# A DLRM tower with CIN layers: the two halves of the batch take the top layers in turn, layer by layer

**Profiler page.** One profiled execution on the slowest core, in us unless ns is written; L12 is line 12 of the kernel. 1 busy time (PEld: TensorE's weight loads), 2 busy tenths in 40 slices (PEclk: granted clock), 3 DMA queues, 4 the chain that ended last, 5 costly groups with the idle time before them and its releaser, 6 DMA issues.

```text
span 2081.2 us, 27440 instructions
## 1 busy us (share of the span) xinstructions
PE 2039.7 (98%) x6876; PEld 1295.8 (62%) x6876; DVE 1985.7 (95%) x915; ACT 1698.3 (82%) x4942; POOL 1417.0 (68%) x832
## 2 busy tenths in 40 slices
PE   4999999999999999999999999999999999999998
PEld 1566666666666666666666666666666666666654
DVE  3999999999999999999999999999999999999991
ACT  2788888888888888888888888888888888888883
POOL 5676777777777777777777777767777777775430
PEclk9999999999999999999999999999999999999999
DMA  7788788788787787788788788888787787887840
GB/s 216 195 219 219 202 219 219 197 222 218 204 221 215 201 218 216 210 217 215 206 215 215 212 217 215 205 216 214 212 216 214 209 215 209 214 219 207 207 122 0
DMA packets 124049, 426.66 MB, mean 205 GB/s; under 512 B 25554, under 2 KB 25938, under 8 KB 115715
## 3 DMA queue, kind: packets, MB, share of 16 engines
q1 hardware_dynamic: 92562, 322.24, 53.1%
q0 software_dynamic: 31472, 104.25, 24.8%
HBM read 195.97 MB, written 12.60 MB: 100 GB/s over the span
## 4 chain that ended last, share of the span: by engine, by line
DVE 38%; PE 19%; issue 19%; DMA 13%; ACT 5%; SPq 4%; DVEq 1%; POOL 1%; ACTq 0%; POOLq 0%
DVE z L500 26%; PE ps L691 13%; DMA rot<-field_rows 10%; DVE z_low L461 6%; DVE z L452 4%; PE ps L669 4%; SPq L229 4%; ACT z_high L596 3%; DVE leftover L437 1%; ACT ps L564 1%; DMA z_parts<-leftover 1%; DMA fields<-field_rows 1%; PE ps L782 1%; DMA x_turned<-x 0%; PE ps L682 0%
## 5 line engine op out<-in xcount | busy, mean ns | idle before, releaser
L342 POOL TENSOR_TENSOR z_low<-z,z_high 128x2048 fp32r<-128x2048 f32 x128 | 593.3, 4635 | 268.4 <-ACT z_high L596 260.5
L596 ACT ACTIVATE z_high<-z 128x2048 fp32r<-128x2048 f32 x320 | 612.5, 1914 | 167.8 <-DVE z L500 167.7
L564 ACT ACTIVATE ps<-ps,b_sb 128x64 f32<-128x64 f32 x2048 | 599.9, 322 | 11.7 <-PE ps L691 7.1
L307 POOL DMA_INDIRECT gathered<-in_table,row_no x256 | 513.0, 2004 | 72.5 <-issue 65.2
L564 ACT ACTIVATION_READ_ACCUMULATOR ps<-ps,b_sb 128x1 f32 x2048 | 496.8, 243 | 0.0
L461 DVE TENSOR_TENSOR z_low<-z,z_high 128x2048 fp32r<-128x2048 f32 x192 | 468.2, 2438 | 14.7 <-ACT z_high L596 11.2
L669 PE MATMUL ps<-z,w_sb 128*128 128x512 f32 x1024 | 463.2, 595 | 6.7 <-ACT ps L564 4.4
L691 PE MATMUL ps<-z,w_sb 128*128 128x512 f32 x1024 | 462.1, 594 | 1.5 <-DVE z L500 1.5
L691 PE MATMUL ps<-z_high,w_high 128*128 128x512 f32 x1280 | 428.5, 456 | 0.0
L691 PE MATMUL ps<-z_low,w_high 128*128 128x512 f32 x1280 | 352.4, 397 | 2.6 <-POOL z_low L342 2.6
L691 PE MATMUL ps<-z_high,w_low 128*128 128x512 f32 x1280 | 350.1, 395 | 0.0
(11 more groups left out here) (55 smaller groups left out, 1319.4 us busy)
## 6 DMA issues: line engine op xcount, KB each, us to landing
rot<-field_rows SPq DMA_DIRECT2D x256, 512.0 KB, 6.5
x_arr<-x SPq DMA_DIRECT2D x128, 512.0 KB, 3.6
x_turned<-x SPq DMA_DIRECT2D x256, 256.0 KB, 4.4
zs<-z POOLq DMA_DIRECT2D x64, 1024.0 KB, 10.8
fields<-field_rows SPq DMA_DIRECT2D x63, 512.0 KB, 5.4
leftover<-field_rows SPq DMA_DIRECT2D x64, 256.0 KB, 7.1
z_parts<-leftover POOLq DMA_DIRECT2D x63, 256.0 KB, 6.9
field_rows<-gathered POOLq DMA_DIRECT2D x62, 128.0 KB, 3.9
```

Source lines behind the costliest of these rows:

```text
L307: pool.indirect_dma_start(gathered[:, j * D:(j + 1) * D], None, table, bass.IndirectOffsetOnAxis(ap=row_no[:, part, n:n + 1], axis=0)).the ...
L342: pool.tensor_tensor(z2_low[:, LOW_SLOT[p], :, :], z[:, SLOT2[p], :, :], z2_high[:, HIGH_SLOT[p], :, :].bitcast(F32), op=ALU.subtract).the ...
L564: last = act.activation(ps[rows, half, at:at + D], ps[rows, half, at:at + D], ACT.Relu, bias=bias[rows, :], accum_out=sums[rows, e:e + 1])
L596: act.activation(z2_high[:, HIGH_SLOT[p], :, :], z[:, SLOT2[p], :, :], ACT.Copy).then_inc(high_ready, 1)
```

**Old kernel.**

- median of 3 runs: 2079.21 us
- profiled execution, its own time: 2082.92 us
- its span in the profile: 2081.2 us
- TensorE busy (matmuls): 2039.7 us, 98%
- VectorE busy: 1985.7 us, 95%
- ScalarE busy: 1698.3 us, 82%
- GpSimd busy: 1417.0 us, 68%
- last chunk's matmuls end, top layers begin: about 2043 us
- last ScalarE instruction ends (`y_sb`, second half): 2079.57 us

**Reference program.**

```python
# B=1024 rows, 32 embeddings of 64 values each, gathered from 32 tables
e = stack([tbl_f[ids[:, f]] for f in range(32)], axis=1)            # (1024, 32, 64)

def _cin_layer(h, h0, W, b):
    Wr = W.reshape(W.shape[0], h.shape[1], h0.shape[1])
    return relu(einsum('bhd,bmd,ohm->bod', h, h0, Wr) + b[None, :, None])

x1 = _cin_layer(e, e, W1, b1)                                        # 128 outputs
next_hidden, direct1 = x1[:, :64], x1[:, 64:]
direct2 = _cin_layer(next_hidden, e, W2, b2)                         # 128 outputs
z = sum(concatenate([direct1, direct2], axis=1), axis=-1)            # (1024, 192)
h = concatenate([z, dense_ctx], axis=1)                              # (1024, 208)
h = maximum(h @ W_top1 + b_top1, 0.0)                                # 208 -> 512
h = maximum(h @ W_top2 + b_top2, 0.0)                                # 512 -> 256
y = h @ W_top3                                                       # 256 -> 1
```

**Modification.** The second half of the batch gets four banks of its own for the top layers, those of `ps2`. TensorE issues layer 1 of both halves, then layer 2 of both, then layer 3 of both, and ScalarE takes its activations in the same order. The matmuls and activations themselves are the same in number and shape. The wait of the second half for `y_ready` is gone; its wait for `kept2` (the last chunk's sums) stays.

```diff
-TOP_STEPS = 7
+TOP1_STEPS, TOP2_STEPS = 8, 4
...
-        top_banks = [ps1[:, 0, :], ps1[:, 1, :], rot_ps[:, 0, :], rot_ps[:, 1, :]]
+
+        top_banks = [[ps1[:, 0, :], ps1[:, 1, :], rot_ps[:, 0, :], rot_ps[:, 1, :]],
+                     [ps2[0][:, 0, :], ps2[0][:, 1, :], ps2[1][:, 0, :], ps2[1][:, 1, :]]]
...
+            sum2(LOOPS, 1)
             for half in range(2):
                 cols = slice(half * HALF, (half + 1) * HALF)
-                if half == 0:
-                    sum2(LOOPS, 1)
                 for m in range(4):
-                    act.wait_ge(top_mm, TOP_STEPS * half + m + 1)
-                    act.activation(h1[:, m, cols], top_banks[m], ACT.Relu,
+                    act.wait_ge(top_mm, 4 * half + m + 1)
+                    act.activation(h1[:, m, cols], top_banks[half][m], ACT.Relu,
                                    bias=bt1_sb[:, m:m + 1]).then_inc(h1_ready, 1)
+            for half in range(2):
+                cols = slice(half * HALF, (half + 1) * HALF)
                 for m in range(2):
-                    act.wait_ge(top_mm, TOP_STEPS * half + 4 + m + 1)
-                    act.activation(h2[:, m, cols], top_banks[m], ACT.Relu,
+                    act.wait_ge(top_mm, TOP1_STEPS + 2 * half + m + 1)
+                    act.activation(h2[:, m, cols], top_banks[half][m], ACT.Relu,
                                    bias=bt2_sb[:, m:m + 1]).then_inc(h2_ready, 1)
-                act.wait_ge(top_mm, TOP_STEPS * (half + 1))
-                act.activation(y_sb[:, cols], top_banks[2][0:1, :], ACT.Copy).then_inc(y_ready, 1)
+            for half in range(2):
+                cols = slice(half * HALF, (half + 1) * HALF)
+                act.wait_ge(top_mm, TOP1_STEPS + TOP2_STEPS + half + 1)
+                act.activation(y_sb[:, cols], top_banks[half][2][0:1, :], ACT.Copy).then_inc(y_ready, 1)
...
+            pe.wait_ge(kept1, CH)
             for half in range(2):
                 cols = slice(half * HALF, (half + 1) * HALF)
-                pe.wait_ge(kept1, CH)
                 pe.wait_ge(kept2, CH - 1 if half == 0 else CH)
                 for m in range(4):
-                    if half:
-
-                        pe.wait_ge(y_ready, 1)
-                    pe.matmul(top_banks[m], wt1a_sb[:, m * P:(m + 1) * P], feat_a[:, cols], start=True, stop=False)
-                    pe.matmul(top_banks[m], wt1b_sb[:, m * P:(m + 1) * P], feat_b[:, cols], start=False,
+                    pe.matmul(top_banks[half][m], wt1a_sb[:, m * P:(m + 1) * P], feat_a[:, cols],
+                              start=True, stop=False)
+                    pe.matmul(top_banks[half][m], wt1b_sb[:, m * P:(m + 1) * P], feat_b[:, cols], start=False,
                               stop=True).then_inc(top_mm, 1)
+            for half in range(2):
+                cols = slice(half * HALF, (half + 1) * HALF)
                 pe.wait_ge(h1_ready, 4 * (half + 1))
                 for m in range(2):
                     for kt in range(4):
-                        last = pe.matmul(top_banks[m], wt2_sb[:, kt, m * P:(m + 1) * P], h1[:, kt, cols],
+                        last = pe.matmul(top_banks[half][m], wt2_sb[:, kt, m * P:(m + 1) * P], h1[:, kt, cols],
                                          start=(kt == 0), stop=(kt == 3))
                     last.then_inc(top_mm, 1)
+            for half in range(2):
+                cols = slice(half * HALF, (half + 1) * HALF)
                 pe.wait_ge(h2_ready, 2 * (half + 1))
                 for kt in range(2):
-                    last = pe.matmul(top_banks[2][0:1, :], wt3_sb[:, kt:kt + 1], h2[:, kt, cols],
+                    last = pe.matmul(top_banks[half][2][0:1, :], wt3_sb[:, kt:kt + 1], h2[:, kt, cols],
                                      start=(kt == 0), stop=(kt == 1))
                 last.then_inc(top_mm, 1)
```

**After the run.** New time over old: 0.9978, so close to no change.

With the change the kernel takes 2076.01 us (median of 10 runs, 2072.89 to 2079.09), before it 2079.3 us (median of 10 runs, 2078.14 to 2084.16). The ratio is 0.9978, with a 95% interval of 0.9969 to 0.9986: faster, by 0.22%. On 2079.3 us the interval is a gain of 2.9 to 6.4 us; the medians alone stand 3.3 us apart. The profiled execution was the slowest of the ten: 2079.09 us, with a span of 2077.4 us.

The account below looks back on a forecast made before the run. The prediction took TensorE to bound the 36 us tail, the only part affected. Removing five stops, 4.7 us, from 2079.2 us gave 2074.5 us, with work, final copy, store and chunks unchanged; the range was 2072.8 to 2079.3 us.

Parts of the forecast that it names:

- All five stops: TensorE idle in the tail, twice ahead of layer 2, twice ahead of layer 3, once ahead of second half's layer 1; 4.0 us.
- The place called tightest: Layer 3 of the second half: four records of 0.43 us (1.7 us) were to cover an activation of 0.69 us.
- The wait for the last chunk's sums: Ahead of second half's layer 1: sums written at 2048.20 us, TensorE arriving at about 2049.8, so no stop.
- The price of a stop: At TensorE's hand-overs between tail layers: 0.94 us each, 0.78 of idle and 0.16 of pipeline drain; five make 4.7 us.
- 0.16 us of drain: TensorE pipeline drain at the turn to layer 2, counted in each stop on top of 0.78 us of idle.
- within 0.3% of before: Whole kernel: time changes by no more than 0.3% either way, given a chance of 0.91.
- the time up to the tail, 2043 us, stays: Chunks ahead of the tail: no instruction changes there, so their 2043 us should stay.
- The feared way to a slower kernel: Tail gives nothing back, main loop falls more often at 2084.16 us or slightly above: 2085 us; slower by over 0.3%: 0.02.

**Why the prediction was right, and where it was off.**

**The main cause.** The kernel is faster because TensorE no longer stands still between dependent top layers. Before, it stopped five times, with 0.77 to 0.78 us of idle each, while ScalarE finished the activation that the next matmul needed. With the two halves taking each layer in turn, the other half's matmuls fill that time, and the tail, the stretch from the first top-layer matmul to the end of the last output copy, fell from 36.67 to 31.78 us, 4.89 us: 3.89 us of it are those idle times, and the other 1.00 us went from TensorE's busy time there, which is what the engine lost in stopping and starting again. The measured ratio of times, 0.9978 (0.9969 to 0.9986), is a gain of 2.9 to 6.4 us and holds that number.

**All five stops go, and no new one comes.** That was the forecast, and the trace after has no idle in the tail. The place called tightest, the second half's layer 3, was given four records (1.7 us) to hide an activation of 0.69 us, and had 0.92 us to spare. The wait for the last chunk's sums, said to be over before TensorE arrives, was over 1.57 us before.

**The price of a stop.** The prediction added 0.16 us of drain to the 0.78 us of idle and came to 0.94 us a stop, 4.7 us in all. The measured 4.89 us is 0.98 a stop. What was left out is small: the sixteen layer-2 records took 7.13 us after a stop and 7.03 us where layer 1 or the other half's layer 2 ran straight into them, which adds 0.2 us for the two layers 2 and brings the sum to 4.9 us. Four layer-3 records took 1.88 us in both cases. The 0.98 us is an average and not the price of every stop. With the new banks but the old order the stop ahead of the second half's layer 1 was gone, and the tail was only 0.81 us shorter (36.67 to 35.86 us). The first records behind a layer 3, whose weights have one column, came late without a stop too: six records took 2.77 us from start to start (2061.89 to 2064.66), where 0.43 us each makes 2.58. A layer 2 right behind a layer 3 took the same 7.13 us without a stop. In the Trainium skill, the page "TensorE: Matmul & The Clock Gate", section "Step-by-step: what each phase is for", says that the drain of one matmul overlaps the fill of the next when they follow each other. The traces agree that they overlap: records last 0.59 us and start 0.43 us apart, and the 0.16 us between the two is what each stop lays bare.

**The order did it, not the banks.** The prediction did not take the two apart. With the new order but the four old banks for both halves, the tail took 31.78 us, the same as with eight banks, and the kernel had a ratio of 0.9971 (0.9957 to 0.9985). With the new banks but the old order only the stop ahead of the second half's layer 1 went, the tail took 35.86 us, and the ratio was 0.9992 (0.9981 to 1.0002). With layer 3 alone put back behind its half's layer 2, two stops came back, the tail took 33.76 us, and the ratio was 0.9992 (0.998 to 1.0004). The timed runs of these two kernels cannot be told from no gain; the lengths of their tails can.

**The time itself.** 2074.5 us was forecast, 2076.01 us measured, inside the range of 2072.8 to 2079.3 and within 0.3% of before, as was held most likely. The gain of 4.7 us agrees with the ratio better than with the medians, which give 3.3 us. The step that did not hold in the traces is the one that said that the time up to the tail, 2043 us, stays. No instruction changed there, but the tail began 1.02 us later in the profiled execution after (the slowest of its ten), and between 2039.12 and 2046.17 us in five profiled executions with the same code ahead of it. The range was widened upwards for the spread of the runs; the single number had none of it, and that 2076.01 us came so near to it is in part luck, as ten executions of the changed kernel lie between 2072.89 and 2079.09 us. The feared way to a slower kernel, no gain in the tail and a main loop at the level of the slowest run before (2084.16 us), did not come.

**What to carry to other kernels.**

Where a short chain of dependent layers ends a kernel and each layer's activation holds up TensorE, cut the batch in two and issue each layer for both halves before the next layer: every stop costs the idle plus the drain (here 0.98 us on average), and it goes away when the other half's matmuls last longer than the activation (here 1.7 us of matmuls against an activation of 0.69 us at the tightest place left 0.92 us). Check whether the old PSUM banks would do before spending new ones: a bank is free again as soon as its activation has read it, which here was at least 0.97 us before TensorE came back to it; the kernel with the old four banks was as fast in the tail as the one with eight. A gain below the spread of the runs is best proved by the length of the stretch in the trace, beside the ratio.

**What the runs showed that was not expected.**

**After one and the same wait, five different times.** Shortly before the tail TensorE waits 2.58 to 2.60 us for a GpSimd product in every trace, and then issues the same 52 matmul records of the last chunks. They took 13.96 us in one execution and 15.37, 15.51, 15.52 and 16.75 us in the others. The fastest is the one whose granted clock stayed at full speed (2.4 GHz): 1.00 in both windows of 4 us from 2026 to 2034 us.

In the slowest, the changed kernel's own, four records that take 1.09 us at full clock took 1.91 us at the half clock (1.2 GHz) from 2029.21 to 2032.63 us, where the granted clock was 0.50. In each of the four executions with a dip the granted clock was full ahead of the wait of 2.6 us and fell during it or soon after it; in the fifth the same wait was followed by no dip. So what came behind the wait took 2.8 us more in one execution than in another. In the Trainium skill, "TensorE: Matmul & The Clock Gate", section "What's actually happening", calls the number of matmuls that run at the half clock at a kernel's start "run-variable". In these five executions the dip near the kernel's end varied too, from none to 0.58 and 0.56 of full speed over two windows of 4 us.

**A head start from the first 60 us lasts.** The new order with the old banks began its tail 4.80 us earlier than the changed kernel, though the code ahead is the same. VectorE's first products of the second layer already stood 2.66 us apart, and the next ones 4.39 us. The timeline of VectorE for the changed kernel, and then for the one with the old banks:

```profile
48.03 4.49 DVE L502 TENSOR_TENSOR z<-x_arr,rot 128x2048 f32<-128x2048 f32 x2 [5.91 <-DMA x_arr<-x]
55.10 2.29 DVE L502 TENSOR_TENSOR z<-x_turned,rot 128x2048 f32<-128x2048 f32 x1 [2.58 <-DMA x_turned<-x]
```
```profile
45.37 4.49 DVE L502 TENSOR_TENSOR z<-x_arr,rot 128x2048 f32<-128x2048 f32 x2 [3.69 <-DMA x_arr<-x]
50.71 2.29 DVE L502 TENSOR_TENSOR z<-x_turned,rot 128x2048 f32<-128x2048 f32 x1 [0.85 <-DMA x_turned<-x]
```

What differs is how long VectorE waits for the spread copies of the first layer's result: 5.91 and 2.58 us in the one, 3.69 and 0.85 us in the other. VectorE is busy 96% of the span, and most of this is never made up: near 2000 us the same product stands 3.43 us apart (1998.57 and 1995.14 us), and the records after the wait of 2.6 us, 16.75 against 15.37 us, bring it to 4.80. The start does not settle everything, though. In the kernel with the new banks and the old order the second of these products began at 55.67 us, only 0.57 us later than in the changed kernel, and its tail began 2.25 us later. Why the transfers of the first 60 us land later in one execution than in another stays open; no run here was made for it.
